# GAT layer 1: chunks of one head by 2048 rows, the adjacency product as one 408-column matmul, normalisation on VectorE

**Profile.** One profiled execution on the slowest core, in us unless ns is written; L12 is line 12 of the kernel. 1 busy time (PEld: TensorE's weight loads), 2 busy tenths in 40 slices (PEclk: granted clock), 3 DMA queues, 4 the chain that ended last, 5 costly groups with the idle time before them and its releaser, 6 DMA issues.

```text
span 5220.0 us, 159565 instructions
## 1 busy us (share of the span) xinstructions
PE 4093.7 (78%) x66018; PEld 3949.2 (76%) x66018; DVE 4349.2 (83%) x5383; ACT 3911.2 (75%) x4917; POOL 1542.5 (30%) x1663
## 2 busy tenths in 40 slices
PE   4577776777677777763989898988989898988894
PEld 2577776777667677752989898988889898888884
DVE  7566666676666666688999999999999999999997
ACT  4566666566566566655998898999998898988894
POOL 6133333333333333346121313132221313131221
PEclk7788889898899898886999999999999999999897
DMA  1999999999999999991333333333333333333336
GB/s 36 160 198 198 200 197 187 191 206 197 190 198 195 192 198 200 189 186 60 112 119 115 117 116 117 120 114 124 110 121 113 117 116 117 120 114 122 104 120 164
DMA packets 794190, 766.28 MB, mean 147 GB/s; under 512 B 555742, under 2 KB 614368, under 8 KB 793504
## 3 DMA queue, kind: packets, MB, share of 16 engines
q1 hardware_dynamic: 692696, 516.52, 41.9%
q0 software_dynamic: 90032, 213.67, 23.9%
q10 hardware_dynamic: 10786, 25.63, 1.5%
HBM read 604.38 MB, written 84.21 MB: 132 GB/s over the span
## 4 chain that ended last, share of the span: by engine, by line
DVE 29%; DMA 26%; SPq 13%; issue 11%; PE 10%; ACT 6%; POOL 4%; POOLq 1%; DVEq 1%; ACTq 0%
DMA work<-work 20%; DVE work L973 18%; SPq L764 12%; PE bank L1017 8%; DVE work L983 8%; ACT work L933 6%; DMA work<-s_rows 2%; DMA adjT<-work 2%; DMA x_dram<-x_in 1%; POOL work L381 1%; DVE work L436 1%; PE bank L573 1%; DVE Xt L440 1%; PE bank L747 0%; DMA work<-agg_dram 0%
## 5 line engine op out<-in xcount | busy, mean ns | idle before, releaser
L1017 PE MATMUL bank<-Xt,work 128*128 128x102 bf16 x49152 | 2393.6, 212 | 336.4 <-DVE work L983 265.6
L1017 PEld LDWEIGHTS bank<-Xt,work 128*128 128x128 fp8e4 x49152 | 2358.4, 99 | 371.7 <-issue 363.9
L933 ACT ACTIVATE work<-work,steep_s 128x1024 fp8e4<-128x1024 f32 x2240 | 2345.5, 1145 | 158.0 <-PE bank L1017 151.6
L747 PE MATMUL bank<-Xt,work 128*128 128x195 bf16 x16384 | 1597.3, 262 | 596.9 <-DVE work L714 592.7
L747 PEld LDWEIGHTS bank<-Xt,work 128*128 128x128 bf16 x16384 | 1520.9, 104 | 673.3 <-issue 644.9
L652 ACT ACTIVATE work<-work,steep_s 128x512 bf16<-128x512 f32 x2048 | 1310.1, 712 | 784.2 <-PE bank L747 707.6
L973 DVE TENSOR_SCALAR work<-work,thr 128x1024 fp8e4<-128x1024 f32 x1856 | 1436.3, 833 | 82.8 <-DMA work<-s_rows 80.0
L711 DVE TENSOR_TENSOR work<-work 128x1024 bf16<-128x1024 bf16 x1024 | 755.0, 777 | 692.2 <-DMA work<-work 679.4
L983 DVE TENSOR_TENSOR work<-work 128x1024 int32<-128x1024 int32 x1024 | 1239.8, 1251 | 8.4 <-ACT work L933 7.1
L714 DVE TENSOR_TENSOR work<-work 128x1024 bf16<-128x1024 bf16 x1024 | 752.8, 775 | 0.0
L1081 POOL TENSOR_TENSOR work<-work 128x816 f32<-128x816 f32 x32 | 87.8, 2744 | 1980.2 <-ACT work L945 1980.2
(11 more groups left out here) (106 smaller groups left out, 1384.3 us busy)
## 6 DMA issues: line engine op xcount, KB each, us to landing
work<-adjT SPq DMA_DIRECT2D x256, 1024.0 KB, 5.8
work<-in_adj POOLq DMA_DIRECT2D x128, 1024.0 KB, 10.2
work<-work POOLq DMA_DIRECT2D x128, 512.0 KB, 11.9
adjT<-work SPq DMA_DIRECT2D x128, 512.0 KB, 6.1
work<-s_rows SPq DMA_DIRECT2D x32, 512.0 KB, 3.9
work<-s_rows ACTq DMA_DIRECT2D x32, 512.0 KB, 6.4
work<-work SPq DMA_TRANSPOSE x512, 6.6
work<-s_rows ACTq DMA_DIRECT2D x32, 256.0 KB, 7.1
```

Source lines behind the costliest of these rows:

```text
L747: last = nc.tensor.matmul(bank[n][:, t * PARTS * K0:(t + 1) * PARTS * K0], m[k % SLOTS][h][:, j, i * P:(i + 1) * P], X0[:, b, h, t, :], st ...
L933: last = nc.scalar.activation(mask8[k % SLOTS][:, h, :, j, :], s1, ACT.Sigmoid, scale=STEEP, bias=steep_s2[:, k * GJ1 + j, w.h + h:w.h + h ...
L1017: last = nc.tensor.matmul(bank[i][:, n * M1:(n + 1) * M1], mask, X1[:, b, o:o + M1], start=b == 0 and n == 0, stop=b == NB - 1 and n == 2, ...
```

**Starting point.**

- time, median of 3 runs: 5212.3 us (5207.23 to 5238.38)
- span of the profiled execution: 5220.0 us
- TensorE matmul busy over the span: 4093.7 us, 78%
- VectorE busy: 4349.2 us, 83%
- ScalarE busy: 3911.2 us, 75%
- GpSimd busy: 1542.5 us, 30%
- first and last mask instruction of layer 1 on VectorE: 2468.7 and 5150.1 us
- granted TensorE clock, mean: 0.910 of full

**Computes.**

```python
x, adj                                  # (8192, 128) f32, (8192, 8192) int32
h = relu(layernorm(x)); x = x + L0(h)   # 2 heads of 64
h = relu(layernorm(x)); x = x + L1(h)   # 8 heads of 16
...
def _L1_gnn_ref(node_features, adjacency_matrix, W_w, W_b, a_w, a_b):
    h = node_features @ W_w.T + W_b
    h_heads = h.reshape(n, H, HD)
    s_src = jnp.einsum('nhd,d->hn', h_heads, a_w[0, :HD])
    s_dst = jnp.einsum('nhd,d->hn', h_heads, a_w[0, HD:])
    scores = s_src[:, :, None] + s_dst[:, None, :] + a_b[0]
    scores = jax.nn.leaky_relu(scores, negative_slope=0.2)
    scores = jnp.where(adjacency_matrix[None, :, :] == 0, -1e9, scores)
    attn = jax.nn.softmax(scores, axis=-1)
    h_agg = jnp.einsum('hij,jhd->ihd', attn, h_heads)
    h_out = h_agg.reshape(n, OUT_C) + node_features
    return jax.nn.elu(h_out)
```

**Patch.** A chunk is now one head by 2048 rows (still 32 chunks of 64 blocks). Masks are 128x2048; ScalarE makes 38 of a chunk's 64, VectorE 26, the latter with two operations (times -STEEP, is_le) and both from one s1 row buffer, which is doubled. One AND per group covers 2048 words. A bank holds five 102-column head tiles, or one tile's adjacency product for all eight heads as 408 columns; a chunk makes that product for two of the sixteen row tiles, so eight chunks make all. Chunks use five banks of a ring of eight. VectorE folds the sums straight out of PSUM, and normalises after every eighth chunk, in steps between the groups; GpSimd does nothing in layer 1, and ScalarE copies nothing. The adjacency has three slots of one group, and is loaded once per head instead of once per two heads, in pieces of 2048 bytes instead of 4096. The loops are written out.

```diff
+ADJ_SLOTS = 3
 S0 = 2
 AHEAD0 = 1
-AHEAD = 2
-SHARED = (3, 5, 7, 9, 11, 13)
-WIDE = 2
+ACT_BLOCKS = (2, 3, 2, 3, 2, 2, 3, 2, 2, 3, 2, 3, 2, 2, 3, 2)
+WIDE = 4
 CW = WIDE * CH
...
         r = Region(0, WORK, work)
-        adj8 = [r.take(fp8, WIDE, JP, CH) for _ in range(SLOTS)]
-        mask8 = [r.take(fp8, 2, WIDE, GJ1, CH) for _ in range(SLOTS)]
-        s1bcA = [r.take(f32, CW) for _ in range(2)]
-        s1bcD = r.take(f32, CW)
-        stage1 = r.take(f32, IW, 3 * 2 * PARTS * K1)
-        ep = r.take(f32, IW, 2, K1)
-        ep2 = r.take(f32, IW, 2, K1)
+        adj8 = [r.take(fp8, WIDE, GJ1, CH) for _ in range(ADJ_SLOTS)]
+        mask8 = [r.take(fp8, WIDE, GJ1, CH) for _ in range(SLOTS)]
+        s1bc = [r.take(f32, CW) for _ in range(2)]
+        sums1 = r.take(f32, IW, 2, K1)
+        acc1 = r.take(f32, IW, H1, K1)
...
-        adj8_v = adjT8.rearrange("(c a) q p n -> c q p a n", a=WIDE)
+        GROUPS = NB // GJ1
+        HALVES = JP // GJ1
+        CHUNKS = H1 * NW
+        M1 = 2 * PARTS * K1
+        U1 = PARTS * K1
+        PER_BANK = 512 // M1
+        BANKS = 5
+        X1 = Xt[:, 0:NB * H1 * M1].rearrange("p (b k) -> p b k", b=NB)
+        X1low = Xt[:, 0:NB * H1 * M1].rearrange("p (b r k) -> p b r k", b=NB, k=2 * M1)[:, :, :, U1:U1 + M1]
+        adj8_v = adjT8.rearrange("(c a) q p (f n) -> c q f p a n", a=WIDE, f=HALVES)
...
+        def low_tiles(h):
+
+            return (IW // H1 * h, IW // H1 * h + 1)
+
+        def bank_work(h, i):
+
+            if i < 3:
+                return [("head", t) for t in range(PER_BANK * i, PER_BANK * (i + 1))]
+            if i == 3:
+                return [("head", 3 * PER_BANK), ("low", low_tiles(h)[0])]
+            return [("low", low_tiles(h)[1])]
+
+        def adj_load(G):
+            c, g = G // GROUPS // H1, G % GROUPS
+            sync.dma_start(adj8[G % ADJ_SLOTS].rearrange("p a j n -> p a (j n)").bitcast(u8),
+                           adj8_v[c, g // HALVES, g % HALVES]).then_inc(adj_in[G % ADJ_SLOTS], 16)
+
+        def early1_sync():
+
+            sync.wait_ge(pro[1].s["v_in_psum"], NB // 2)
+            for G in range(ADJ_SLOTS):
+                adj_load(G)
+
+        def main1_sync():
+            def s1_load(n):
+                sync.dma_start(s1bc[n % 2], s1row1[n // H1, n % H1].unsqueeze(0).to_broadcast([P, CW])).then_inc(s1_in[n % 2], 16)
+
+            s1_load(0)
+            for n in range(CHUNKS):
+                for g in range(GROUPS):
+                    G = n * GROUPS + g
+                    if G >= ADJ_SLOTS:
+                        sync.wait_ge(group_done, G - ADJ_SLOTS + 1)
+                        adj_load(G)
+                    if g == 2 and n + 1 < CHUNKS:
+                        if n >= 1:
+                            sync.wait_ge(side_act, n * GROUPS)
+                            sync.wait_ge(side_dve, n * GROUPS)
+                        s1_load(n + 1)
+                    if g == GROUPS - 1 and n % H1 == 0 and n >= H1:
+                        sync.wait_ge(agg_ready, n // H1)
+                        sync.dma_start(aggchunk[n // H1 - 1], agg_view).then_inc(agg_stored, 16)
+            sync.wait_ge(agg_ready, NW)
+            sync.dma_start(aggchunk[NW - 1], agg_view).then_inc(agg_stored, 16)
...
+        agg_view = low1.rearrange("p i h k -> p (i h k)")[:, 0:IW * D].rearrange("p (i d) -> p i d", d=D)
+
+        def main1_act():
+            for n in range(CHUNKS):
+                act.wait_ge(s1_in[n % 2], 16 * (n // 2 + 1))
+                s1 = s1bc[n % 2].rearrange("p (a n) -> p a n", a=WIDE)
+                for g in range(GROUPS):
+                    G = n * GROUPS + g
+                    if G >= SLOTS:
+                        act.wait_ge(group_done, G - SLOTS + 1)
+                    for j in range(ACT_BLOCKS[g]):
+                        last = nc.scalar.activation(mask8[G % SLOTS][:, :, j, :], s1, ACT.Sigmoid, scale=STEEP,
+                                                    bias=steep_s2[:, g * GJ1 + j, n % H1:n % H1 + 1], saturate=False)
+                    last.then_inc(side_act, 1)
...
+            def masks(n, g):
+                G = n * GROUPS + g
+                h = n % H1
+                if G >= SLOTS:
+                    dve.wait_ge(group_done, G - SLOTS + 1)
+                s1 = s1bc[n % 2].rearrange("p (a n) -> p a n", a=WIDE)
+                for j in range(ACT_BLOCKS[g], GJ1):
+                    last = nc.vector.tensor_scalar(mask8[G % SLOTS][:, :, j, :], s1, -STEEP, steep_s2[:, g * GJ1 + j, h:h + 1],
+                                                   ALU.mult, ALU.is_le, saturate=False)
+                last.then_inc(side_dve, 1)
+                dve.wait_ge(adj_in[G % ADJ_SLOTS], 16 * (G // ADJ_SLOTS + 1))
+                dve.wait_ge(side_act, G + 1)
+                dve.wait_ge(side_dve, G + 1)
+                m = mask8[G % SLOTS].rearrange("p a j n -> p (a j n)").bitcast(i32)
+                m0 = adj8[G % ADJ_SLOTS].rearrange("p a j n -> p (a j n)").bitcast(i32)
+                nc.vector.tensor_tensor(m, m, m0, ALU.bitwise_and).then_inc(mask_ready, 1)
+
+            def fold(out, ps):
+
+                return nc.vector.tensor_reduce(out, ps.rearrange("p (u t k) -> p u k t", t=PARTS, k=K1), axis=AX.X, op=ALU.add)
+
+            def copy_out(n, i):
+
+                ps = bank[(BANKS * n + i) % 8]
+                if i < BANKS - 1:
+                    dve.wait_ge(sums_ready, (BANKS - 1) * n + i + 1)
...
+                    dve.wait_ge(group_done, (n + 1) * GROUPS)
+                flat = sums1.rearrange("p i m k -> p (i m) k")
+                if i < 3:
+                    last = fold(flat[:, 2 * PER_BANK * i:2 * PER_BANK * (i + 1), :], ps[:, 0:PER_BANK * M1])
+                elif i == 3:
+                    if n % H1 == 0 and n >= H1:
+                        dve.wait_ge(agg_stored, 16 * (n // H1))
+                    fold(flat[:, 2 * 3 * PER_BANK:, :], ps[:, 0:M1])
+                    last = fold(low1[:, low_tiles(n % H1)[0], :, :], ps[:, M1:M1 + H1 * U1])
+                else:
+                    last = fold(low1[:, low_tiles(n % H1)[1], :, :], ps[:, 0:H1 * U1])
+                last.then_inc(bank_free, 1)
+
+            def scales(c, h):
+                return (bc(v[:, c * IW:(c + 1) * IW, h], K1) for v in (Ai, Ci))
+
+            def combine(n, k):
+
+                c, h = n // H1, n % H1
+                A, C = scales(c, h)
+                up, down = sums1[:, :, h % 2, :], sums1[:, :, 1 - h % 2, :]
+                before()
+                if k == 0:
+                    dve.wait_ge(bank_free, BANKS * (n + 1))
+                    step(nc.vector.tensor_tensor(up, up, A, ALU.mult))
+                    step(nc.vector.tensor_tensor(down, down, C, ALU.mult))
+                else:
+                    step(nc.vector.tensor_tensor(acc1[:, :, h, :], up, down, ALU.subtract))
+
+            def norm(c, k):
+
+                before()
+                if k == 0:
+                    step(nc.vector.tensor_tensor(low1, low1, bc(Ci[:, c * IW:(c + 1) * IW, :], K1), ALU.mult))
...
+                elif k == 5:
+                    step(nc.vector.reciprocal(rec1, acc1[:, :, :, HD1]))
+                else:
+                    nc.vector.tensor_tensor(agg_view.rearrange("p i (h d) -> p i h d", d=HD1), acc1[:, :, :, 0:HD1], bc(rec1, HD1),
+                                            ALU.mult).then_inc(agg_ready, 1)
+
+            def side_work(n, g):
+
+                if g == 1:
+                    copy_out(n, 0)
+                    copy_out(n, 1)
+                elif g == 2:
+                    copy_out(n, 2)
+                    copy_out(n, 3)
+                elif g == 3:
+                    copy_out(n, 4)
+                elif g == 4:
+                    combine(n, 0)
+                elif g == 5:
+                    combine(n, 1)
+                elif 6 <= g < 13 and n % H1 == H1 - 1:
+                    norm(n // H1, g - 6)
+
+            for n in range(CHUNKS):
+                dve.wait_ge(s1_in[n % 2], 16 * (n // 2 + 1))
+                for g in range(GROUPS):
+                    masks(n, g)
+                    if n >= 1:
+                        side_work(n - 1, g)
+            for g in range(GROUPS):
+                side_work(CHUNKS - 1, g)
 
         def main1_pe():
...
-                    for i in range(IW):
-                        half, cols = i // IB, slice(i % IB * P, (i % IB + 1) * P)
-                        if b == 0:
-                            wait_alone(pe, bank_free, at(c, IW, i + 1))
-                        for n in range(3):
-                            if n < 2:
-                                mask, o = mask8[k % SLOTS][:, n, half, j, cols], (w.h + n) * M1
-                            else:
-                                mask, o = adj8[q % SLOTS][:, half, part * GJ1 + j, cols], w.h * M1 + M1 // 2
-                            last = nc.tensor.matmul(bank[i][:, n * M1:(n + 1) * M1], mask, X1[:, b, o:o + M1],
```

(157 more changed lines are left out.)

50 lines of the change are left out of this document (10 added, 40 removed).

**Predicted.** VectorE bound the kernel before; after, three engines near 72 to 74 us a chunk, plus waits, gave 76.5 against 83.8, saving 7.3 x 32 = 234 us with the tail about even: 4980 us, range 4890 to 5110.

**Effect.** Change in run time: -3.3%.

The kernel after took 5056.9 us (median of 4 runs, 5048.6 to 5060.2), against 5218.5 us for the kernel before (4 runs, 5207.2 to 5238.4): a ratio of 0.9671, 95% interval 0.9642 to 0.9701. It is 162 us faster. The kernel before's median is here 6 us above the one the prediction started from.

The account below looks back on a forecast made before the run.

Parts of the forecast that it names:

- the tail of the mask times: VectorE's masks in the kernel before: median 0.75 us, mean 0.83, tail to 2.43, put down to GpSimd's bursts.
- a wide mask put at 1.2 us: VectorE's masks at 2048 columns: estimated 1.2 us each, so 26 are 31 us of a chunk.
- Folding, combining and normalising on VectorE: VectorE, per chunk: folding PSUM, combining and an eighth of the normalisation touch about 4,900 elements, 6 us at 1.22 ns each.
- The instruction costs in the sum: Layer 1, per chunk: ScalarE 72 us, VectorE 74 us, TensorE 72 us, from estimated times of their instructions.
- The named way to slower: VectorE's two-operation masks lose the double rate: 26 x 1.07 us more per chunk, ending near 5800 us; slower had 0.07.
- the one on the three adjacency slots: Layer 1's adjacency: load, AND and matmuls, 5.8 + 2.2 + 4.5 over three slots, are already 4.2 us a group.
- semaphore turns: VectorE, per chunk: semaphore turns add perhaps 1.5 us, within its 74 us.
- the 76.5 forecast: Layer 1's chunk: three engines near 72 to 74 us with little slack lose some at waits, so 76.5 us.
- The prediction's threshold: Layer 1's adjacency loads: at 9.5 us each the kernel would end level, near 5200 us; same had 0.06.
- The tail stays about even: The part of the kernel after layer 1's chunks: its time was to stay about even.

**Why the prediction was nearly right, and where it failed.**

The forecast was 4980 us, within 4890 to 5110; the kernel took 5056.9. Direction and mechanism held, and the time lies within the range; the saving came out at 162 us, where 234 were summed.

**The main cause is that GpSimd fell silent.** In the kernel before, VectorE bounded layer 1, and in the 20 us of a chunk in which GpSimd normalised, a mask on VectorE took 1.02 us in place of 0.68 (read in one chunk). With GpSimd's arithmetic left out of the kernel before, and nothing else touched, it took 5062.3 us, ratio 0.9697 (0.9656 to 0.9738), against 0.9671 (0.9642 to 0.9701) for the whole change. The reverse holds too: with GpSimd given 29 us of work per chunk, the new kernel took 5316.5 us and lost all it had won. The prediction read the tail of the mask times (median 0.75, mean 0.83, longest 2.43 us) as GpSimd's doing, which was right, but gave it no price of its own: it went into the sum only through a wide mask put at 1.2 us. The Trainium skill, page "GPSIMD Engine Reference", section Specifications, lists the SBUF interfaces as shared with VectorE, with contention against instructions in a two-port mode or with two SBUF inputs; the ANDs have two SBUF inputs, and the masks' time fits a two-port mode; both slowed beside GpSimd, the ANDs less (1217 to 1251 ns in the mean at the old width). The runs show the clash, not its port.

**All the rest of the change comes to about nothing, as gains and costs cancel.** With GpSimd's work left out the old kernel's chunk fell from 83.7 to 78.7 us, and the whole change brought it to 78.2. That the two agree is chance: the first leaves out the combining and normalising, which the new kernel has to do on VectorE. In the new kernel, per chunk:

- Width saves some 4.5 us of VectorE's work: 26 x (2 x 0.69 - 1.25) on masks and 16 x (2 x 1.18 - 2.29) on ANDs. Cutting VectorE's instructions in half again cost 65 us in time, 1.6 us a chunk, as its wait for the adjacency shrank at the same time.
- The work of six narrow masks went to ScalarE, about 4 us (6 x 0.69), and the wait for the single s1 buffer went, 2.5 us (80.0 us over 32 chunks).
- Folding, combining and normalising on VectorE cost 6.3 us, forecast as 6. This is the price of silencing GpSimd, so without the three gains above the move would have brought nothing (an estimate from these terms; no run has the move alone).
- The new wait for the adjacency costs 3.8 us (120.6 over 32). So gains of 11 us stand against costs of 10.

**The instruction costs in the sum were right.** A wide mask was put at 1.2 us and the busy time gives 1037.9/832 = 1.25; the AND at 2.2 and it took 2.29; a ScalarE mask at 2.0, and it took 1.99; TensorE at 72 us a chunk, with 71.7 busy (2218.7 of 2420 us, times 78.2). VectorE was put at 74, of which 1.5 for semaphore turns, and was busy 72.9 (2256.1 of 2420 us, times 78.2). The named way to slower, masks with two operations at half the rate, did not come. The Trainium skill, page "VectorE: DVE Perf Modes", section on the perf-mode tier table, gives 1227 ns for an fp32 tensor_scalar of 2048 elements and 2293 ns for an fp32 tensor_tensor; this trace has 1281 for the mask, and 2293 for the AND, whose words are int32.

**The step that fell short is the one on the three adjacency slots.** A slot is free again only when its load, its AND and its matmuls have followed one another, once per three groups. The prediction named this as a risk, "5.8 + 2.2 + 4.5 over three slots, are already 4.2 us a group", but gave it no term in the sum. A load took 6.4 us in the new kernel, an AND 2.3, a group's matmuls 4.5: 13.2 over three is 4.4 us, against 78.2/16 = 4.9 us for a group, so half a microsecond is left in the mean. But VectorE's work is uneven. It makes one mask or two, so its ANDs start 3.6 or 4.8 us apart when nothing holds them, 12.0 to 13.2 us for three groups, and its folds and combining are bunched in five of a chunk's sixteen groups. In the others it comes round sooner than the load. VectorE in the kernel after, two ANDs three groups apart, with the wait in brackets:

```profile
3536.09 2.29 DVE L983 TENSOR_TENSOR work<-work 128x2048 int32<-128x2048 int32 x1 [0.47 <-DMA work<-adjT]
...
3549.81 2.29 DVE L983 TENSOR_TENSOR work<-work 128x2048 int32<-128x2048 int32 x1 [0.59 <-DMA work<-adjT]
```

The second starts 13.7 us after the first, 0.6 of them spent waiting for its load. The AND waited for the adjacency 168 times in 512. With the loads left out a chunk took 75.1 us; with four adjacency slots and three mask slots it took 76.2, and the kernel 5004.4 us, at the same traffic. So the slot count set the wait and not the doubled traffic as such; what the load's 0.6 us more (6.4 against 5.8, the median of 256 loads in the kernel before) adds was not separated. The time of a chunk beyond VectorE's busy time had been put at 4.0 us (1.5 for semaphore turns, and 2.5 for waits, a guess without working) and was 5.3 (78.2 against 72.9), 3.8 of it for the adjacency. That the chunk with four slots lies so near the 76.5 forecast is partly the luck of that guess. The prediction's threshold was off as well: by its own formula loads of 9.5 us give 16 x (9.5 + 2.2 + 4.5)/3 = 86 us a chunk, slower than before by some 80 us and not level.

**"The tail stays about even" was wrong by about 19 us.** The kernel before started the final stage 8 us after the last matmul (5157.8 to 5165.7 us), since the loads of rows normalised earlier were issued at once, and GpSimd finished the last chunk beside them. Now all eight heads of the last 2048 rows are folded and normalised on VectorE after the last matmul, and SyncE issues the final stage's loads only behind the store of those rows (L939), the loads of rows normalised long before included. The timeline of the kernel after (start, duration):

```profile
4965.00 1.30 DVE L987 TENSOR_REDUCE work<-bank 128x34 f32<-128x102 f32 x3 [0.21 <-PE bank L1092]
...
4978.84 2.29 DVE L1041 TENSOR_TENSOR work<-work,x_in 128x2048 f32<-128x2048 f32 x1
4981.15 0.37 SPq L939 DMA_DIRECT2D agg_dram<-work  x1
4981.56 1.80 SPq L1118 DMA_DIRECT2D work<-h_dram  x1
...
4992.56 1.23 DVE L1143 SCALAR_TENSOR_TENSOR work<-work 128x1024 f32<-128x1024 f32 x1 [11.43 <-DMA work<-agg_dram]
```

The last matmul ends at 4965.7, and the final stage starts at 4992.6: 27 us and not 8, 15.5 of them VectorE's work and 11.4 in which it stands idle for the loads. Whether loads issued ahead of that store win any of it back was not tried. Together the chunk, (78.2 - 76.5) x 32 = 54 us, and the tail, 19, are 73 of the 77 us by which the forecast was short; the 4 left are less than the spread in when layer 1 begins.

A wait that TensorE had not had before, for VectorE's folds at the fourth bank of a chunk (64.3 us between 2600 and 4900 us), was not in the sum by name. Folding one step earlier took 1.3 us off the chunk and cut the wait for the adjacency too, from 113.4 to 69.5 us; on the kernel's time, 5030.6 us, that is not clear of the interval. The fourth slot took off 2.0 us, and as both relieve the same wait the two gains need not add up. The two together, and a better share between the engines, were not tried.

**What to carry to other kernels.**

When mean and median of one engine's instruction differ, lay its busy time beside the stretches in which another engine works, before counting that other engine as off the path: here 20 us of GpSimd work a chunk, which nothing waited for, cost VectorE 5 us a chunk. Leaving that work out of the old kernel is one small run, and it gives the price of the clash before a large rewrite; what the work costs where it goes instead has to be counted beside it (6.3 us a chunk here). And a ring (the slots used in turn) is not safe when its loop time is under the mean period: where consecutive steps are uneven, count the slack against the shortest run of steps that uses each slot once, and spend memory on the ring that is waited for rather than on the one that is not.

**What the runs showed of the hardware.**

GpSimd and VectorE slow each other. In the new kernel a mask of 128x2048 went from 1280 to 1447 ns in the mean with GpSimd working 29 of 86 us, and an AND from 2293 to 2408 ns. Short instructions that ran wholly beside GpSimd's bursts rose most: 128x272 f32 tensor_tensors went from 435 to 1070 ns. GpSimd seems to suffer too: its 128x816 subtraction took 2.43 us in the median of 32, 2.23 and 2.37 in the two lines below, and 1.90 us, the least of all, for the last chunk, when the masks had ended:

```profile
3561.51 2.23 POOL L1081 TENSOR_TENSOR work<-work 128x816 f32<-128x816 f32 x1 [60.94 <-ACT work L945]
...
3645.01 2.37 POOL L1081 TENSOR_TENSOR work<-work 128x816 f32<-128x816 f32 x1 [60.94 <-ACT work L945]
```

Pieces of 2048 bytes in place of 4096 hardly hurt: 231 GB/s at a DMA share of 0.76, against 117 at 0.37 in the kernel before, is 304 against 316 GB/s per full share, and a 1 MB load landed after 6.4 us in place of 5.8, with nearly twice the traffic around it.
